# Two attention layers and a GIN layer on one core: GIN sums by counted units of 8 nodes, and a bound on every row gather

## What was changed

1. Each of the gathers of `k.src_idx` carries a bound, `bounds_check=N - 1, oob_is_err=False`: an index above 3124 is not an error, and its row is not fetched. In the set-up, one more DVE operation replaces the source of each slot that the unit doesn't own by NONE = 4096 (12,500 of the 112,500 slots). As such rows of `xs` then hold whatever was there, `prepare_layer` sets all of `xs` to one instead of one column.
2. AHEAD becomes (1, 3): layer 1 fetches 1 chunk in `prepare_layer`, layer 2 still 3.
3. The set-up no longer loads the sources and previous destinations as described, compares neighbours, stores the outcome or transposes the sources.
4. `neighbour_sums` is rewritten. 240 units are gathered as before; the rest of the edges is covered by 960 counted units of 8 destinations instead of 32 (16 of these to a turn, 60 turns, written out without a loop). The one-hot of (b, destination) has 25 x 8 = 200 columns, one matmul counts, ScalarE leaves the counts of two units at once, and 25 matmuls of 192 columns serve 16 units. The sums of the counted units go to HBM and come back every 4 turns as a block of 64 units, which one matmul per turn adds to the window sums within the loop. The units of 8 are worked out in the preparation block, from the edges loaded anew: the matmuls with `pick` take each unit's tile.

```diff
-AHEAD = 3
+NONE = 4096
+AHEAD = (1, 3)
@@ build_staircase @@
-                ld.start(dprev_i[1:BLK, :], bass.AP(a["dst"].tensor, KT * T - 1, [[KT * T, BLK - 1], [1, 1]]), elements=True)
-                la.start(k.same_d.rearrange("(p e) -> p e", p=BLK), same_edge[:])
+                link(dve.scalar_tensor_tensor(out=srcf[:], in0=srcf[:], scalar=-float(NONE), in1=ge0[:],
+                                              op0=ALU.add, op1=ALU.mult))
@@ prepare_layer, edge_pass @@
-                    pool.memset(lay.xs[r][:, :, D:XW], 1.0).then_inc(s["ones"], 1)
+                    pool.memset(lay.xs[r][:], 1.0).then_inc(s["ones"], 1)
-                                                bass.IndirectOffsetOnAxis(k.src_idx[:, u:u + 1], 0)).then_inc(lay.gath[u // CU], 16)
-                rows(0, AHEAD * CU)
+                                                bass.IndirectOffsetOnAxis(k.src_idx[:, u:u + 1], 0),
+                                                        bounds_check=N - 1, oob_is_err=False).then_inc(lay.gath[u // CU], 16)
+                rows(0, lay.ahead * CU)
@@ neighbour_sums, preparation (DVE, then TensorE, then DVE) @@
+                    for i in range(KT):
+                        link(dve.tensor_scalar(upto[:, i, :], units_n[0:BLK, :], key[:, i:i + 1], None, ALU.is_le))
+                        link(dve.scalar_tensor_tensor(out=pick[:, i, :], in0=units_n[0:BLK, :], scalar=kprev[:, i:i + 1], in1=upto[:, i, :],
+                                                      op0=ALU.is_gt, op1=ALU.mult))
...
+                    for i in range(3):
+                        for h in range(2):
+                            for t in range(KT):
+                                pe.matmul(ps[2 * i + h][0:T, 0:HALF], tiles[:, t, i, :], pick[:, t, h * HALF:(h + 1) * HALF],
+                                          start=t == 0, stop=t == KT - 1)
+                    for b in range(EB):
+                        for t in range(KT):
+                            ins = pe.matmul(ps_n[0:BU, b:b + 1], upto[:, t, b * BU:(b + 1) * BU], ones[:],
+                                            start=t == 0, stop=t == KT - 1)
...
@@ neighbour_sums, a turn on TensorE @@
+                    def count(i, j):
+                        n = i * PAIRS + j
+                        pe.wait_ge(s["hot"], 2 * n + 2)
+                        if n >= 2:
+                            pe.wait_ge(s["left"], n - 1)
+                        for u in range(2):
+                            v = 2 * n + u
+                            pe.matmul(ps_c[n % 2][0:T, u * KEYS:(u + 1) * KEYS], ohr[v % HR][:], ohk[v % HR][:],
+                                      start=True, stop=True).then_inc(s["counted"], 1)
...
+                        if AT[j] == 0 and AT[j + 1]:
+                            pe.wait_ge(s["left"], (e + 1) * PAIRS)
+                            if e:
+                                pe.wait_ge(s["reduced"], e)
+                        for t in range(AT[j], AT[j + 1]):
+                            ins = pe.matmul(ps_s[:, 0:S3], cnt[e % CR][:, t, :, :].rearrange("r u n -> r (u n)"),
+                                            x3[:, t, :, :].rearrange("r s d -> r (s d)"), start=t == 0, stop=t == NT - 1)
...
+                    for i in range(TURNS):
+                        for j in range(PAIRS):
+                            count(i, j)
+                            if j == 0 and i:
+                                add_rows(i - 1)
+                            if j == 1 and 6 <= i and (i - 6) // Q < EB - 1:
+                                add_block((i - 6) // Q, (i - 6) % Q)
+                            if i:
+                                multiply(i - 1, j)
@@ a turn on DVE @@
+                    for i in range(TURNS):
+                        for u in range(GR_U):
+                            hot(i * GR_U + u)
+                            if u == 3:
+                                nodes(i)
+                            if u == 7 and i >= 2:
+                                reduce(i - 2)
```

More of the change, by code:

```diff
@@ L839, in _ @@
             def _(pool):
-                for c in map(fixed, range(AHEAD, NCH)):
+                for c in map(fixed, range(lay.ahead, NCH)):
                     if c.after(XR):
@@ new lines, in neighbour_sums @@
+        winhot8 = sbuf(nc, octx, nm + "winhot8", [BU, EB, Q, NW])
+        both = sbuf(nc, octx, nm + "both", [T, EU, 2])
+        rows_n = sbuf(nc, octx, nm + "rows_n", [T, T], BF16)
+        keys_n = sbuf(nc, octx, nm + "keys_n", [T, KEYS], BF16)
+        x3 = sbuf(nc, octx, nm + "x3", [T, NT, 3, D], BF16)
+        s = {n: semaphore(nc, k, nm + n) for n in (
+            "iota", "load", "before", "cleared", "part", "rest", "dve", "split", "picked", "hot", "counted", "left",
+            "summed", "reduced", "ohn_ready", "p_summed", "p_left", "win_summed", "blk_used", "agg_a", "agg_b", "agg_store")}
@@ new lines, in _ @@
+                    add_rows(TURNS - 1)
+                    for j in range(PAIRS):
+                        multiply(TURNS - 1, j)
+                    for n in range(TURNS - 6, (EB - 1) * Q):
+                        add_block(n // Q, n % Q)
+                    for b in range(PB):
+                        c = in_block(b)
+                        pe.wait_ge(load[b], 16)
+                        for g in range(Q):
+                            pe.matmul(ps_w[g][0:NW, 0:W4], winhot[c, b, :], blocks[c, b, g * W4:(g + 1) * W4], start=False, stop=False)
@@ L1770, in _ @@
+                    pe.wait_ge(blk_in[(EB - 1) % 2], 16 * ((EB - 1) // 2 + 1))
+                    for g in range(Q):
+                        pe.matmul(ps_w[g][0:NW, 0:W4], winhot8[:, EB - 1, g, :], blk[(EB - 1) % 2][:],
+                                  start=False, stop=True).then_inc(s["win_summed"], 1)
                 @block.scalar
                 def _(act):
-                    for b in range(1, NB, 2):
-                        act.dma_start(blocks[:, b, :], k.sum_d.rearrange("(u n) d -> u (n d)", n=WN)[b * BLK:(b + 1) * BLK, :]).then_inc(load[b], 16)
@@ new lines, in leave_rows @@
+                    def leave_rows(i):
+                        act.wait_ge(s["p_summed"], i + 1)
+                        if i >= PQ:
+                            act.wait_ge(p_stored[i % PQ], 16 * (i // PQ))
+                        act.activation(rows[i % PQ][:], ps_p[:, 0:D], ACT.Copy).then_inc(s["p_left"], 1)
+                    for i in range(TURNS):
+                        for j in range(PAIRS):
+                            leave(i, j)
+                            if j == 1 and i:
+                                leave_rows(i - 1)
```

520 lines of the change are left out of this document (237 added, 283 removed).

## What the kernel has to compute

```python
e = leaky_relu(xl[src] + xr[dst], 0.2)          # xl = x @ Wl, xr = x @ Wr, per head
logits = einsum('ehd,hd->eh', e, att)
a = exp(logits - segment_max(logits, dst)[dst])
out = segment_sum((a / segment_sum(a, dst)[dst])[:, :, None] * xl[src], dst).mean(axis=1) + bias
```

```python
agg = segment_sum(x[src], dst)
h = relu((x + agg) @ W1 + b1); h = relu(h @ W2 + b2); x = layernorm(x + h @ W3 + b3)
```

## The kernel as it stood

| engine | busy us | share of the span | instructions |
|---|---|---|---|
| PE | 3613.5 | 78% | 26052 |
| PEld | 2398.6 | 52% | 26052 |
| DVE | 3032.0 | 66% | 7207 |
| ACT | 1745.0 | 38% | 3840 |
| POOL | 3075.0 | 67% | 2383 |

### One profiled run, no edit

How to read it: one execution, slowest core, us unless ns; L and a number is a source line. 1 busy time by engine, 2 the same in 40 slices (tenths; PEclk the granted TensorE clock), 3 DMA queues, 4 the chain that set the end, 5 groups by cost and what they waited for, 6 DMA issues and landing times. The chain is left out here.

```text
span 4615.0 us, 99783 instructions
## 1 busy us (share of the span) xinstructions
PE 3613.5 (78%) x26052; PEld 2398.6 (52%) x26052; DVE 3032.0 (66%) x7207; ACT 1745.0 (38%) x3840; POOL 3075.0 (67%) x2383
## 2 busy tenths in 40 slices
PE   0379999999999999853787787878787557777776
PEld 0136666666666666732455555545454435555553
DVE  3448878787878788743466566555555567888762
ACT  3244444444444444221343333333333124444431
POOL 4675777676767775247688888888887437777640
PEclk9889999999999999666898888888888659999997
DMA  2123333333333343221233333333332211111121
GB/s 59 45 49 86 88 82 82 79 82 78 84 79 84 80 89 70 55 65 41 56 77 70 73 68 72 66 71 68 69 69 58 45 27 31 30 30 30 30 69 41
DMA packets 637398, 291.37 MB, mean 63 GB/s; under 512 B 473861, under 2 KB 596137, under 8 KB 635616
## 3 DMA queue, kind: packets, MB, share of 16 engines
q1 hardware_dynamic: 280360, 106.68, 10.6%
q0 software_dynamic: 118464, 85.47, 10.5%
q10 hardware_dynamic: 238040, 93.16, 8.0%
HBM read 172.17 MB, written 110.24 MB: 61 GB/s over the span
## 5 line engine op out<-in xcount | busy, mean ns | idle before, releaser
L924 PE MATMUL L_e_ps_z<-L_e_xT,L_w_abs 128*128 128x500 f32 x2700 | 1518.3, 648 | 21.6 <-issue 11.5
L845 POOL DMA_INDIRECT L_e_xs<-in_x_dram,src_idx x840 | 1121.4, 1335 | 450.5 <-issue 243.9
L845 POOL DMA_INDIRECT L_e_xs<-x_d,src_idx x840 | 1115.8, 1328 | 286.4 <-issue 255.7
L978 PEld LDWEIGHTS L_e_ps_v<-L_e_xs,L_e_p 125*128 125x128 f32 x5400 | 865.7, 206 | 681.5 <-issue 583.7
L1023 ACT ACTIVATE L_e_rl<-L_e_ps_z 128x500 f32<-128x500 f32 x1350 | 788.2, 587 | 799.7 <-PE L_e_ps_z L924 593.8
L978 PE MATMUL L_e_ps_v<-L_e_xs,L_e_p 125*128 125x65 f32 x5400 | 806.2, 276 | 46.5 <-DVE L_e_acc L1208 44.2
L1208 DVE SCALAR_TENSOR_TENSOR L_e_acc<-L_e_acc,L_e_row,L_e_ps_v 128x130 f32<-128x130 f32 (+1 forms) x1440 | 449.1, 312 | 450.6 <-PE L_e_ps_v L978 251.1
L1570 POOL DMA_INDIRECT g_xs<-x_d,g_idx x400 | 489.1, 1223 | 201.5 <-issue 196.0
L911 PE MATMUL L_e_ps_x<-ident,L_e_xs 125*64 125x125 f32 x1800 | 291.8, 287 | 371.8 <-DMA L_e_xs<-x_d,src_idx 209.8
L1016 ACT ACTIVATE L_e_xT<-L_e_ps_x 128x500 f32<-128x500 f32 x450 | 264.3, 587 | 595.2 <-PE L_e_ps_x L914 388.2
L924 PEld LDWEIGHTS L_e_ps_z<-L_e_xT,L_w_abs 128*128 128x128 f32 x2700 | 431.1, 199 | 107.1 <-issue 48.2
(11 more groups left out here) (286 smaller groups left out, 4358.4 us busy)
## 6 DMA issues: line engine op xcount, KB each, us to landing
L_v_d<-L_e_acc ACTq DMA_DIRECT2D x225, 260.0 KB
L_e_dlb<-dloc_d SPq DMA_DIRECT2D x90, 468.8 KB
L_v_d<-L_e_acc ACTq DMA_DIRECT2D x225, 130.0 KB
L_e_xw<-x_d SPq DMA_DIRECT2D x1800, 12.0 KB
L_e_xs<-in_x_dram,src_idx POOLq DMA_INDIRECT x900
L_e_xs<-x_d,src_idx POOLq DMA_INDIRECT x900
g_xs<-x_d,g_idx POOLq DMA_INDIRECT x400
sum_d<-g_sums SPq DMA_DIRECT2D x125, 32.0 KB
```

The source lines that it names most:

```text
L845: pool.indirect_dma_start(xs[c.slot(XR)][:, n, 0:D], None, lay.x_rows, bass.IndirectOffsetOnAxis(k.src_idx[:, u:u + 1], 0)).then_inc(gath[ ...
L924: pe.matmul(ps_z[(C * g + part) % ZR][:, 0:QT], lay.w_abs[:, part * 128:(part + 1) * 128], xT[q][:], start=True, stop=True).then_inc(s["z_ ...
L978: ins = pe.matmul(ps_v[u // 2 % 2][:, u % 2 * VX + v * XW:u % 2 * VX + (v + 1) * XW], p[st % 3][:, u % NQ, v, :, :].rearrange("e n h -> e ...
```

## A guess before measuring

Layer 2 was taken to go at GpSimd's gather pace, layer 1 at TensorE's, GIN near GpSimd's: 4616.8 - 6 - 43 + 6 - 45 + 60 - 270 - 31 = 4288, stated as 4285 us, range 4190 to 4490.

## Measured

Change in run time: -6.0%.

The changed kernel takes **4334.97 us** (median of 8 runs, 4329.38 to 4351.71) against 4616.26 (8 runs, 4603.5 to 4619.78): ratio **0.940**, 95% interval 0.939 to 0.942. I had forecast 4285 in a range of 4190 to 4490, faster with 0.82. The time lies in the range, 50 us above the forecast. That is the sum of one term with the wrong sign and several smaller misses the other way, so the stages have to be looked at one by one. The profiled execution after took 4344.84 us, with a span of 4343.1 against 4615.0 before: 271.9 us to account for.

The account below looks back on a forecast made before the run.

Parts of the forecast that it names:

- The bound on each gather: Layer 2's 900 gathers: skipped rows save half their price, -0.05 us each, -45 us (-99 to +270).
- rival of a gather dearer by less than 0.25 us: GpSimd's gathers: the bound makes each dearer by under 0.25 us, total 4340 to 4607 us; chance 0.15.
- The other rival, +0.30 and slower: GpSimd's queue in layer 2: each gather dearer by more than 0.25 us, 4728 us at +0.30; chance 0.15.
- GIN's loop: 60 turns of GIN sums at 6.95 us, GpSimd leading by a hair: 417 us against 695, -270 us.
- today's factor of 1.15: GIN's loop: a turn takes 1.15 times its largest resource, as before the change; 1.15 x 6.05 = 6.95 us.
- The rival of a 9 us turn: GIN's loop: DVE and GpSimd exclude each other, or the turn's chain slows it; +123 us, 4408 us; chance 0.15.
- GIN's preparation: Ahead of GIN's loop: loads, DVE, TensorE, then DVE again, 78 us against 17.8, +60 us (+40 to +85).
- Start of layer 1's pass: Block ahead of layer 1's pass: 20 early gathers instead of 60, DVE then ending the block; -43 us.
- the cover holds: Layer 1's first chunks: they land before TensorE wants them; otherwise each chunk loses under 2 us until the ring fills.
- End of GIN: After GIN's loop: 21 us instead of 52 us of loads and matmuls, -31 us (-38 to -20).
- Whole memsets: Ahead of each layer: six larger memsets at 1.1 us; covered in layer 1, +6 us in layer 2 (+3 to +10).
- Layer 1's pass: Bounded gathers in layer 1: nothing, within GpSimd's slack; a loss counts only beyond 0.24 us per gather.

Follow-up runs that it names:

- m_gather: Changed kernel with 54 gathers added between set-up and layer 1, varying rows, bound and stopped rows; 4411.44 us.
- g_nogather: Changed kernel without bounds and without the 240 gathers of GIN's loop; 4348.37 us, its GIN loop 360.4 us.
- b_ahead: Kernel before the change with AHEAD = (1, 3) alone; 4557.69 us, ratio 0.9888.
- third set: Runs on one chip, kernel before at 4750.61 us; the one meant, bounding layer 1's gathers alone with GIN's preparation reordered, took 4301.69 us.
- p_pace: Changed kernel without bounds, with a one-element GpSimd memset after each gather of layer 1's pass; 4351.67 us, ratio 0.9177.
- a_best: Changed kernel without bounds, with GIN's preparation reordered so that matmuls and DVE work overlap; 4384.58 us, ratio 0.9266.

## Review

### Why the prediction came out as it did

**The bound on each gather: wrong, and in sign.** I took half a row's price off each gather, -0.05 us and -45 in layer 2. Measured: +0.06 on each gather, +42.3 in the pass and +3.1 in its 60 early gathers, +45.4. What failed is the choice between two far ends, -0.11 and +0.30: I let the saving on stopped rows decide and set the price of the test at nothing, and m_gather shows that the saving is zero and the test has a price. My rival of a gather dearer by less than 0.25 us, to which I gave 0.15, is what happened in layer 2; the total stayed below that case's range only through the terms below. The other rival, +0.30 and slower, falls: the gap is unchanged.
The Trainium skill, GPSIMD Engine Reference, "3.1 Elementwise — side-by-side cycle accounting", prices data-dependent branching at about 12 cycles per element; from it I had estimated 1.25 us for 125 elements by one core and 0.16 by eight. The measured 0.057 agrees with neither, and the 32-row gather, with a quarter of the elements, still pays 0.045: it isn't a price per element here.

**GIN's loop: the size nearly right, the reason wrong.** Predicted -270 at 6.95 us a turn, with GpSimd ahead by a hair and today's factor of 1.15. Measured -279 to the last reduce, at 6.83 a turn, with DVE busy throughout. DVE's own work is 5.99 us a turn (g_nogather), where I had summed 5.9; GpSimd's is 4 x 1.57 = 6.28, also below 6.83. What fills the turn is DVE's 5.99 and the 0.84 by which a turn with its 4 gathers is longer than one without: what they hold DVE. The factor 1.15, put on GpSimd's pace, came out near that by chance. The rival of a 9 us turn falls; its exclusion exists, but takes 0.84 us a turn and not the 3 of that rival.

**GIN's preparation: the order right, two prices wrong.** Predicted +60, measured +48.2. DVE's 31 us and the 48 picks at 13 came out as 30.8 and 12.91. The 120 one-column matmuls took 4.21 us instead of 12: I had priced each at 0.1 with no row of so narrow a one, and they go at 0.035. The loads took 6.4 us from the first one's issue to DVE's first operation on them, instead of the 11.3 carried over from the set-up.

**Start of layer 1's pass: right in size, one sign missed.** -43 and -6 predicted, -49.5 measured together, of which set-up 4.8; b_ahead alone gave -47.3 at the same point. I had said that the cover holds, with no wait for a chunk in the first four; TensorE waits for one once, 7.2 us.

**End of GIN: right**, -31 predicted, -33 measured (54.4 to 21.0 us between the loop's last reduce and the load of the sums). **Whole memsets**, predicted +6: the stage grew by 4.5.

**Layer 1's pass: "nothing" was wrong.** I argued that a dearer gather counts there only beyond 0.24 us, since GpSimd has slack. That bounds the loss and says nothing of a gain. The pass became 8 us shorter in the pair that was forecast; b_ahead, without a bound, has the same length, so these 8 need not be the bound's. But on two other chips the pass with a bound was 87 and 107 us shorter than without (1676.3 against 1763.5, 1677.2 against 1784.1), for a reason that stays open. There the whole change has a ratio of 0.917 to 0.919. That the kernel before is 127 to 140 us slower on those chips would follow from its gathers having no bound; no trace of it there was taken.

**The sum.** Against the 4288 of my terms the profiled 4344.84 is 57 us more: the bound +90, the preparation -12, the loop -9, layer 1's pass -8, the rest -4. Errors of 33 us hid a part of one of 90.

### What to carry to other kernels

Where a term is chosen between a saving and a charge that no row shows, both can be absent or present on their own: price the two apart, and don't let a plausible saving stand for their difference. A bound on a gather is not to be spread over every gather for uniformity, but tried pass by pass: here it costs 43 us in the pass that goes at the gathers' pace, helps by 87 to 107 us on two of three chips in the one that TensorE paces, without a known cause, and with it on that one alone, and the preparation overlapped, the kernel is 52 us faster than the change as made (third set). An experiment that is to slow something has to be read first for whether it did: p_pace's filler lay inside a gap. And a stage in which one engine waits for nothing is bound by it even when another engine's sum of prices looks larger.

### What the runs showed of the hardware that I had not expected

- A gather with a bound costs 0.045 to 0.057 us more on GpSimd, almost whatever its rows, and stopping 109 of 125 rows saves 5 ns (m_gather).
- A gather holds DVE operations that are under way in about its last half microsecond to its own end: all 280 one-hots over 0.5 us end with a gather, and without gathers there is none (g_nogather). It takes 0.19 to 0.21 us of DVE's time per gather on average; writing the results through other views left that as it was.
- A one-element memset of 0.09 us between two gathers costs 0.01 us, as it lies in the gap of 0.30 that would be there anyway (p_pace).
- TensorE takes 4.21 us for 120 matmuls of one column right behind the 48 picks, at a granted clock of 0.91, and 6.56 us in a_best, where they come after 49.77 us of idling, at 0.50, the lower of the two levels.
- The same kernel differs between chips by up to 140 us of 4610, while the kernel after, with its bound, stays within 20 of its 4335. Layer 1's pass without a bound took 1673.6 and 1685.5 us on the first, 1763.5 to 1782.2 on the second, 1784.1 on the third (1709.1 with the memsets of p_pace), and with it 1664.1 to 1679.1 on all.
